# A fused attention and mixture-of-experts layer: when the first routing picks and row scatters are made

### What does this kernel compute?

```python
xf = xn.reshape(-1, 128)                      # 8192 tokens
shared = sum(_ffn(xf, sw1[i], sw2[i], sw3[i]) for i in range(2))
logits = xf @ router_w.T + expert_bias        # 8 experts
rw, sel = jax.lax.top_k(logits, 2)            # the two picks of each token
rw = softmax(rw)
combine = einsum('tk,tke->te', rw, one_hot(sel, 8))
for e in range(8):                            # each token counts for its two experts
    out += combine[:, e:e+1] * _ffn(xf, w1[e], w2[e], w3[e])
# _ffn(x, w1, w2, w3) = (silu(x @ w1.T) * (x @ w3.T)) @ w2.T
```

### What was edited?

The picks of chunk 0 leave the routing stage. VectorE makes them in the first round of the shared stage, two or three parts in a unit, and the last part in the first unit of the second round; the picks of chunks 1 to 3 move by four units. GpSimd makes no scatter in the routing stage; all 128 are made in the shared stage. `ALONE` keeps its value, 10.

```diff
-EARLY = 14
@@ route_block, gpsimd
             pool.memset(zeros[:, :, :], 0.0).then_inc(consts, 1)
-            picker["scatter"](pool, 0, EARLY)
@@ route_block, tensor
                     logits(c)
-                    if c == 1:
-                        pe.wait_ge(consts, 1)
-                        picker["count_before"](pe, 0)
@@ route_block, vector
-            pick, PARTS = picker["pick"], picker["PARTS"]
...
-                    if (c, j) == (2, 1):
-                        picker["begin_vector"](dve)
-                        dve.wait_ge(consts, 1)
-                        dve.wait_ge(logits_read, 1)
-                        for part in range(PARTS - 1):
-                            pick(dve, 0, part)
-                    if (c, j) == (2, 2):
-                        pick(dve, 0, PARTS - 1)
@@ shared_block
-    FIRST_UNIT = 0
+    FIRST_UNIT = UNITS
+    FIRST_PARTS = {0: (0, 1), 1: (2, 3), 2: (4, 5, 6), 4: (7,)}
@@ while_vector
+            if n == -1 and u == 0:
+                begin_vector(dve)
+            for part in FIRST_PARTS.get(n * UNITS + u, ()):
+                pick(dve, 0, part)
             unit = n * UNITS + u - FIRST_UNIT
             if 0 <= unit < PICK_UNITS:
                 pick(dve, 1 + unit // PARTS, unit % PARTS)
@@ while_tensor
+            if n == 0 and u == 3:
+                count_before(pe, 0)
@@ scatter
-            picker["scatter"](pool, EARLY, TOP_K * TB)
+            picker["scatter"](pool, 0, TOP_K * TB)
```

More of the change, by code:

```diff
@@ L1157, in shared_block @@
         (sel1, sel2, upto, slot1, slot2, m1, m2, slot_no1, slot_no2, region, ps_place, step, placed,
-         scattered, by_token, by_expert, pick, count_before) = (picker[k] for k in (
+         scattered, by_token, by_expert, pick, count_before, begin_vector) = (picker[k] for k in (
             "sel1", "sel2", "upto", "slot1", "slot2", "m1", "m2", "slot_no1", "slot_no2", "region",
-            "ps_place", "step", "placed", "scattered", "by_token", "by_expert", "pick", "count_before"))
+            "ps_place", "step", "placed", "scattered", "by_token", "by_expert", "pick", "count_before",
+            "begin_vector"))
         count, tiles, tiles_upto, slots_over, moved_by = (sb(name, [P, E]) for name in (
```

### Where does the old version spend its time?

How to read it: one execution, slowest core, us unless ns; L and a number is a source line. 1 busy time by engine, 2 the same in 40 slices (tenths; PEclk the granted TensorE clock), 3 DMA queues, 4 the chain that set the end, 5 groups by cost and what they waited for, 6 DMA issues and landing times.

```text
span 1097.1 us, 26346 instructions
## 1 busy us (share of the span) xinstructions
PE 1029.4 (94%) x8255; PEld 564.8 (51%) x8255; DVE 940.6 (86%) x1369; ACT 873.2 (80%) x1629; POOL 587.7 (54%) x624
## 2 busy tenths in 40 slices
PE   3489999997999999979999999999999999999998
PEld 2267777775778888723333333333333333333333
DVE  6868876565877888799999999999999999999992
ACT  4456666666777777639999999999999999999997
POOL 0557777704433334234647565765666475657446
PEclk9689999998999999959999999999999999999999
DMA  9124556555776666414444444444444444344421
GB/s 262 34 86 146 200 208 232 188 172 181 207 198 184 181 183 186 116 50 102 112 113 101 111 101 96 110 115 107 100 110 115 102 109 108 95 99 115 100 59 41
DMA packets 128281, 143.68 MB, mean 131 GB/s; under 512 B 17248, under 2 KB 82208, under 8 KB 128160
## 3 DMA queue, kind: packets, MB, share of 16 engines
q1 hardware_dynamic: 119968, 125.34, 43.4%
q0 software_dynamic: 8192, 16.79, 5.0%
HBM read 64.46 MB, written 43.55 MB: 98 GB/s over the span
## 4 chain that ended last, share of the span: by engine, by line
PE 54%; ACT 2%; DVE 1%; issue 0%; DVEq 0%
PE ps_out L558 26%; PE ps_t L540 23%; PE ps_s L530 2%; PE ps_t L521 2%; ACT oT L614 1%; DVE maxima L655 1%; ACT probs L632 0%; DVE attn L682 0%; DVE recip L678 0%; DVE total L317 0%; DVEq L219 0%; DVE shift L665 0%; DVEq L653 0%
## 5 line engine op out<-in xcount | busy, mean ns | idle before, releaser
L655 DVE TENSOR_REDUCE maxima<-ps_s 128x2 fp32r<-128x1024 f32 x512 | 587.4, 1214 | 12.3 <-PE ps_s L530 12.3
L632 ACT ACTIVATE probs<-ps_t 128x512 f32<-128x512 f32 x1024 | 538.5, 600 | 50.6 <-PE ps_t L540 31.7
L540 PE MATMUL ps_t<-q_stack,k_stack 32*128 32x512 f32 x1024 | 330.1, 497 | 0.5 <-ACT probs L632 0.5
L558 PE MATMUL ps_out<-probs,v_one 128*18 128x256 f32 x4096 | 321.7, 387 | 5.1 <-ACT oT L614 2.1
L540 PEld LDWEIGHTS ps_t<-q_stack,k_stack 32*128 32x128 f32 x1024 | 153.0, 182 | 227.6 <-ACT probs L632 129.3
L530 PE MATMUL ps_s<-k_stack,q_stack 32*128 32x512 f32 x1024 | 260.9, 506 | 7.6 <-DVE maxima L655 5.2
L1122 POOL DMA_INDIRECT slots_dram<-xn,slot_in x128 | 136.5, 1066 | 83.7 <-issue 40.9
L1613 POOL TENSOR_TENSOR t_w<-tile_w_raw,t_w 128x768 fp32r<-128x768 f32 x39 | 72.6, 1862 | 149.6 <-ACT t_w L1709 149.6
L429 POOL DMA_INDIRECT routed<-routed_dram,slot_tile x128 | 122.0, 953 | 36.6 <-issue 34.4
L558 PEld LDWEIGHTS ps_out<-probs,v_one 128*18 128x18 f32 x4096 | 69.2, 96 | 130.1 <-ACT probs L632 76.9
L473 POOL TENSOR_TENSOR attn<-turned,recip 128x256 f32<-128x256 f32 x31 | 19.9, 641 | 186.4 <-DVE recip L671 186.4
(11 more groups left out here) (173 smaller groups left out, 1492.5 us busy)
## 6 DMA issues: line engine op xcount, KB each, us to landing
k_stack<-k_terms SPq DMA_DIRECT2D x64, 256.0 KB, 3.8
q_stack<-q_terms SPq DMA_DIRECT2D x64, 256.0 KB, 4.5
tile_w_raw<-experts_dram SPq DMA_DIRECT2D x39, 384.0 KB, 3.3
tile_xt<-slots_dram SPq DMA_DIRECT2D x39, 256.0 KB, 3.8
routed_dram<-y_out SPq DMA_DIRECT2D x39, 256.0 KB, 3.4
xn<-x_dram SPq DMA_DIRECT2D x16, 256.0 KB, 5.3
scale_of<-scale_dram SPq DMA_DIRECT2D x16, 256.0 KB, 4.7
s_res<-x_dram SPq DMA_DIRECT2D x16, 256.0 KB, 3.1
```

The source lines that it names most:

```text
L540: pe.matmul(ps_t[:, at, :], k_stack[rows, g, m * P:(m + 1) * P], q_stack[rows, g, :], start=True, stop=True, tile_position=(j * ROWS, 0)). ...
L558: mm = pe.matmul(ps_out[j * ROWS:j * ROWS + 2 * PAIR_ROWS, cols], v_one[:, par, m, g * GROUP + j, c0:c0 + 2 * PAIR_ROWS], probs[:, m, j, c ...
L632: act.activation(probs[:, m, j, :], ps_t[:, at, :], ACT.Exp).then_inc(t_freed, 1)
L655: dve.tensor_reduce(maxima[:, par, j * NB + n:(j + 1) * NB + n + 1:NB], ps_s[:, at], AX_X, ALU.max).then_inc(s_freed, 1)
```

### How fast was the old version?

| | |
|---|---|
| time, median of 3 runs | 1099.83 us (1099.49 to 1102.78) |
| the profiled execution's own time | 1098.98 us |
| its span in the trace | 1097.1 us |
| PE, TensorE matmuls, busy | 1029.4 us (94%) |
| DVE, VectorE, busy | 940.6 us (86%) |
| ACT, ScalarE, busy | 873.2 us (80%) |
| POOL, GpSimd, busy | 587.7 us (54%) |
| scatters `slots_dram<-xn,slot_in` | 128, 136.5 us busy, 1066 ns each |
| mean granted TensorE clock | 0.973 |

### What was expected?

VectorE bounds the routing stage, GpSimd's 128 scatters the shared stage: 71.4 + 127 x 1.41 = 250.5 us, landed about 252, so its end comes 16 us later, the saved 7.5 us included; predicted 1116.0 us, range 1109 to 1122.

### Did it help?

Slower: a run takes 1.9% more time than it did.

The kernel after takes 1120.55 us (median of 4 runs, 1118.93 to 1122.01), the kernel before 1099.66 us beside it: 1.0188 times as long, 95% interval 1.0171 to 1.0205. It is 21 us slower; the span of the profiled executions grew by 23.1 us, from 1097.1 to 1120.2 us. Nearly all of this lies ahead of the routed stage: the issue of its first own load moved from 258.45 to 281.01 us, 22.6 us, and the busy times of TensorE's matmuls in the attention loops are the same within 0.2 us.

What follows compares the result with a forecast made beforehand.

Steps and rivals of the forecast that it cites:

- The step: Routing stage: VectorE is the busy engine; about 7.0 us of picks go, perhaps 0.5 us more through a shorter TensorE gap.
- the forecast gain: Routing stage: 7.0 us of picks plus perhaps 0.5 us through TensorE, 7.5 us saved in all.
- The forecast start of 53.4 us: Shared stage: predicted to start near 53.4 us instead of 60.96.
- Forecast at 71.4 us: Shared stage: first scatter at 71.4 us, 18 us after the stage's start; before, the chain began at 60.96.
- not 18: Shared stage: 18 us taken from its start to the first scatter; five units are about 15.4 us, with doubled parts.
- The forecast had it there at 228.6 us: End of shared stage: SyncE would arrive near 228.6 us and stand until about 252.
- The other outcome: Shared stage: scatters keep the shortest pace, 1.26 us, end at 232 us; time 1096 us; chance of faster 0.07.
- the forecast pace: GpSimd's chain in the shared stage: 1.41 us from scatter to scatter, the last at 250.5 us.
- half a microsecond of landing: End of the chain: last scatter ended at 251.5 us, landed at about 252.
- up to a microsecond for a lower clock: After SyncE's long stall: the TensorE clock may fall too, costing up to a microsecond.
- not 16: End of shared stage: scales, last projections and stage end come 252 - 236 = 16 us later, the saved 7.5 us inside.

### Why was the prediction right, and where its sizes were off?

**What was forecast.** The forecast was 1116 us, 1109 to 1122, slower with a chance of 0.89: the 14 scatters that used to be made in the routing stage join a chain in the shared stage that starts later, the chain ends behind SyncE's arrival, and everything in SyncE's queue behind the wait comes late. Measured were 1120.55 us, in the range and 4.6 us above the centre.

**The main cause, shown.** The cost is the later end of the chain of scatters (row writes that GpSimd issues one after another), behind which SyncE waited 22.4 us, from 233.3 to 255.7 us, before it could issue anything else. Before the change it did not wait there: the chain ended at 221.5 us, 14.6 us ahead of the fetch of the first routed tiles (236.1 us), which stands behind the wait. A fetch that has to wait comes 2.1 us behind the end of the last scatter's row (254.46 to 256.54 after the change), so 12.5 us were slack. With 18 scatters left out and all else of the change kept, the kernel took 1096.74 us, 0.9967 (0.9950 to 0.9984) of before; with 14 left out, 1.0005 (0.9989 to 1.0021). With the picks left in the routing stage and only the scatters deferred it took 1.0073 (1.0046 to 1.0100). Start and length thus each eat into one slack: with the later start alone (14 left out) the chain ended 12.3 us later, with the 14 more scatters alone 20.3 us later, with both 32.9 us later (254.46 against 221.53).

**The routing stage.** The step said that VectorE bounds it and that taking 7.0 us of picks away brings 7 us, and perhaps 0.5 us more through TensorE. VectorE's normalising of the third four batches moved by 6.5 us, the start of the shared stage by 5.8 us. The difference is not the work of the change: TensorE's transposes were already slower before the first instruction that the change moved (26.9 us). At 24.33 us four of them took 1.09 us in the kernel after and 0.63 us in the kernel before:

```profile
24.33 1.09 PE L826 MATMUL ps_turn<-ident,xn 128*128 128x128 f32 x4 [0.64 <-ACT xn L841]
```

```profile
24.33 0.63 PE L828 MATMUL ps_turn<-ident,xn 128*128 128x128 f32 x4 [0.64 <-ACT xn L846]
```

The granted clock reads 1.00 from 24.0 to 27.6 us in both, so the rows do not say why. It differs between executions of kernels that are alike up to there: with 14 scatters left out the same transposes took 0.63 us, as before the change, and the shared stage started at 53.02 us, 7.3 us earlier; with 18 left out they took 1.09 us, and it started at 53.91 us. Like compared with like, the forecast gain came. The forecast start of 53.4 us was itself 0.6 us too late, since 7.5 us had been taken from the first scatter (60.96 us) and not from the stage's start (60.32 us).

**The start of the chain.** Forecast at 71.4 us, measured 74.35. The stage started 1.1 us later than forecast, and from there it was 19.8 us to the first scatter, not 18. In the first round TensorE waits 3.1 us for VectorE before it can count the rows of other partitions (`count_before`), since VectorE makes three parts of the pick in the unit just ahead of that count:

```profile
PE ps_place L1098 <- DVE earlier L1077: 3.1, 1, 3.1
```

In the shared stage before, TensorE did not wait at a count. Behind that gap its granted clock was 0.61 (68 to 71 us). The early rounds ate most of the routing stage's gain: at round 15 SyncE could have issued the fetch at about 234.2 us, 2.0 us ahead of the kernel before, not 5.8. The forecast had it there at 228.6 us. That miss cost the forecast nothing, since SyncE stood until the scatters had landed anyway.

**The pace.** Forecast 1.41 us from scatter to scatter, taken from the mean of the kernel before; measured (253.50 - 74.35) / 127 = 1.41 us. The other outcome needed 1.26 us, the shortest row with its gap. What separates the two in the rows is VectorE. In the kernel after, 43 scatters began within the first 0.51 us of a VectorE operation that reads two tiles in SBUF, the on-chip memory for tiles (`s_x_lo`, `s_p_lo` or `zT`, 0.68 us each). Every one of them ended 1.52 or 1.53 us after that operation had started, so the later it began, the shorter it was, from 1.47 us down to 1.01. Two such pairs:

```profile
212.71 0.68 DVE L1776 TENSOR_TENSOR s_p_lo<-s_prod,s_p_hi 128x512 fp32r<-128x512 f32 x1
212.89 1.35 POOL L1108 DMA_INDIRECT slots_dram<-xn,slot_in  x1 [0.30 <-issue]
...
218.65 0.68 DVE L1776 TENSOR_TENSOR s_p_lo<-s_prod,s_p_hi 128x512 fp32r<-128x512 f32 x1
218.76 1.41 POOL L1108 DMA_INDIRECT slots_dram<-xn,slot_in  x1 [0.30 <-issue]
```

Scatters that began inside `s_prod` or `y_out`, of the same size but with one source in PSUM (TensorE's output memory), took 0.97 us. The 43 hold 13.8 of the 14.4 us by which the 128 rows exceed 0.97 us each. In the rounds from about 173 to 230 us the chain makes exactly eight scatters in a round of 11.42 us. So the forecast pace held because the rounds of the shared stage stayed as they were. This is read from rows; no run took those VectorE operations away.

**From the last scatter to the fetch.** Forecast half a microsecond of landing, measured 2.1 us from the end of the last scatter's row (254.46) to the fetch (256.54). SyncE's wait ended at about 255.7 us (232.84 + 0.48 + 22.4), 1.3 us after the row; the other 0.8 us SyncE needs before the first fetch with no wait at all (before: 0.85 us, from 235.27 to 236.12). The Trainium skill says why such a row ends early: on "Perfetto Trace Analysis", section "DMA Instruction — SWDGE (GPSIMD)", the reported end is the moment when the descriptors have been written, not when the data have moved. The trace agrees, by those 1.3 us.

**The tail.** Forecast up to a microsecond for a lower clock; measured 2.7 us, 15.1 us from the scales to the last stores instead of 12.4. Of this 0.7 us lies before TensorE's first projection, as the scales landed later (5.4 us from their issue to `zT` instead of 4.7), and 2.0 us behind it, where the clock acts: 9.0 us from that projection to the last stores instead of 7.0. TensorE had stood for 22.8 us, the granted clock was 0.50, and the first two projections took 2.08 us; before, at 1.00, 1.12:

```profile
246.01 1.12 PE L1293 MATMUL ps_made<-zT,wp 128*128 128x512 f32 x2 [0.32 <-DVE zT L1272]
```

From 272 to 278 us the clock was 1.00 again. The Trainium skill, "TensorE: Matmul & The Clock Gate", section "What's actually happening", has these two levels, 1.2 GHz when idle and 2.4 GHz when busy; the trace agrees with 0.50 and 1.00. With the scatters deferred alone the hole was 8.4 us and the same stretch behind it took 9.0 us; with 14 left out the hole was 2.7 us and it took 9.2 us; with 18 left out there was no hole, and it took 7.0 us. The price hangs on the fall of the clock, not on the length of the hole.

**The sum.** The fetch came 20.4 us later (256.54 against 236.12), not 16: 3.0 us for the start of the chain, 1.6 us between its end and the fetch. The path from the fetch to the scales was 0.6 us shorter than before, and the tail 2.7 us longer: 22.5 us at the last stores (275.52 against 252.98), and 23.1 us in the span. The gain of the routing stage is inside the 20.4, as the prediction had it; it does not show by itself because the end hangs on the chain.

**What of the cost was avoidable.** With the fetch of the first routed tiles moved behind everything else in SyncE's queue the change took 1105.59 us, 1.0044 (1.0030 to 1.0058) of before. The stall then holds back only the routed stage, whose transposes start at 261.8 us (255.6 before the change, 278.1 after it).

### What carries over to other kernels?

A chain on an engine that looks idle by its share (GpSimd 53%) can still have an end that matters: take its start, its number of links and its pace from the rows, and compare its end with the moment when someone first waits for it. Here 12.5 us of slack hid the chain; a later start or 14 more links used it up, and both together made a wait of 22.4 us. Then look at what stands in the waiting queue behind the wait: here unrelated loads and stores were delayed with it, and were about 15 of the 21 us. When a hole opens in TensorE's work and its granted clock falls, add what the work behind it loses, here 2.0 us.

### What did the runs show of the hardware that was not expected?

- The row of an indirect DMA that GpSimd issues grows when it begins inside a VectorE operation with two source tiles in SBUF, as if it had to let that operation end first. Over the six traces 246 scatters of the shared stage began within the first 0.51 us of one (0.68 us long), and 242 of them ended 1.51 to 1.56 us after its start, the other four 0.2 to 0.3 us later. At its shortest the row is 0.96 to 0.97 us, with 0.30 us to the next. No run took the VectorE operations away.
- The engines need not stand still for the short pace: in the routing stage of the kernel before, scatters followed each other 1.27 to 1.31 us apart from 36.93 to 52.25 us with VectorE, ScalarE and TensorE at work, and with 14 left out eleven followed each other 1.27 us apart from 84.3 to 98.3 us.
- GpSimd stood 3.1 us before the 114th scatter of the shared stage in each of the runs that made as many: at 220.57 us before (its last one), at 234.69 us after, at 220.41, 232.63 and 234.57 us in the runs with the scatters deferred, with 14 left out and with the fetch put last. With 110 scatters it did not occur. It goes by the position in the stage's program and not by time, nor by the number of scatters in the whole kernel, since the kernel before had already made 14 in the routing stage. What it waits for no row names, and no run tested it.
